# A decoder's first expert mixture with SiLU as one activation on 800 columns, and its recurrence with the loops written out

### Which function is being tuned?

```python
def _L0_attn_ref(x, decay, Wr, br, Wg, bg, Wo, bo, ln_w, ln_b):
    decay_factor = jax.nn.sigmoid(decay)
    one_minus = 1.0 - decay_factor
    z = jax.nn.sigmoid(jnp.einsum('bld,ed->ble', x, Wg) + bg)
    def step(h, inp):
        x_t, z_t = inp
        pred_x = h @ Wr.T + br
        error = x_t - pred_x
        h_new = decay_factor * h + one_minus * (z_t * error)
        return (h_new, h_new)
    _, ys = jax.lax.scan(step, h0, (x_t_first, z_t_first))      # 100 steps
    ...

def _L0_ffn_ref(...):                  # 1600 tokens, 8 experts, inner width 256
    scores = jax.nn.softmax(flat @ router_weight.T + router_bias, axis=-1)
    topk_w, topk_idx = jax.lax.top_k(scores, 2)
    gu = jnp.einsum('th,ehn->ten', flat, gate_up_proj) + gate_up_bias
    gate = jnp.minimum(gu[..., :I], 7.0)
    up = jnp.clip(gu[..., I:], -7.0, 7.0)
    glu = gate * jax.nn.sigmoid(gate * 1.702)
    act = (up + 1.0) * glu
    down = jnp.einsum('tei,eih->teh', act, down_proj) + down_bias
    ...                                # the two chosen experts, weighted, are summed
```

### What was edited?

In the mixture ScalarE computes SiLU of 1.702 x gate in one activation on both units of an expert (800 columns), which replaces the sigmoid (400 columns) and GpSimd's multiplication. That yields 1.702 times the wanted value, so `w_down` is divided by 1.702 once, by ScalarE in the routing stage. VectorE clips up and joins with 800 columns at a time, and the tiles of gate, up and glu are doubled. In the recurrence the loops of TensorE and VectorE become 99 steps of straight code with constant addresses and counts.

```diff
 def recurrence(...):
-            with pe.Fori(0, (L - 2) // 2) as i:
-                predict(2 * i + 1, 1)
-                predict(2 * i + 2, 0)
-            predict(L - 1, 1)
+            for t in range(1, L):
+                predict(t, t % 2)
...
-            with dve.Fori(0, EARLY) as i:
-                step(2 * i + 1, 1)
-                step(2 * i + 2, 0)
-            dve.wait_ge(s_late, 6)
-            with dve.Fori(EARLY, (L - 2) // 2) as i:
-                step(2 * i + 1, 1)
-                step(2 * i + 2, 0)
-            step(L - 1, 1)
+            for t in range(1, L):
+                if t == 2 * EARLY + 1:
+                    dve.wait_ge(s_late, 6)
+                step(t, t % 2)
...
 def route(...):
+            if not pair_softmax:
+                flat = w_down[:, :, :, :].rearrange("p e a d -> p (e a d)")
+                act.activation(flat, flat, ACT.Copy, scale=1.0 / STEEP).then_inc(s_high, 1)
...
 def experts(...):
-                pe.wait_ge(s_hid, U * g + chunks * (e + 1))
+                pe.wait_ge(s_hid, E * g + e + 1 if gated else U * g + chunks * (e + 1))
...
             def _(act):
                 def group(g):
-                    for u in range(U):
-                        if u % 2 == 0:
-                            take_shares(act, g, u // 2)
-                        act.wait_ge(s_mm, U * g + u + 1)
-                        if not first(g, u, 2):
-                            act.wait_ge(s_hid, U * g + u - 1)
-                        act.activation(up[:, u % 2, :], banks[:, 2 * (u % 2) + 1, 0:N], ACT.Identity, ...)
-                        act.wait_ge(s_gate, U * g + u + 1)
-                        act.activation(sig[:, u % 2, :], gate[:, u % 2, :], ACT.Sigmoid, scale=1.702).then_inc(s_sig, 1)
+                    for e in range(E):
+                        take_shares(act, g, e)
+                        if not first(g, e, 2):
+                            act.wait_ge(s_hid, E * g + e - 1)
+                        for j in range(2):
+                            act.wait_ge(s_mm, U * g + 2 * e + j + 1)
+                            act.activation(up[e % 2][:, j, :], banks[:, 2 * j + 1, 0:N], ACT.Identity, ...)
+                        act.wait_ge(s_gate, U * g + 2 * e + 2)
+                        act.activation(glu[e % 2][:, :, :], gate[e % 2][:, :, :], ACT.Silu, scale=STEEP).then_inc(s_glu, 1)
...
             def _(pool):
                 def group(g):
-                    for u in range(U):
-                        pool.wait_ge(s_sig, U * g + u + 1)
-                        pool.tensor_tensor(glu[:, u % 2, :], gate[:, u % 2, :], sig[:, u % 2, :], ALU.mult).then_inc(s_glu, 1)
-                        if u % 2 and u != 5 and (u >= 5 or not first(g)):
-                            add_up(pool, *lagged(g, u // 2 - LAG))
+                    for e in range(E):
+                        if e != LAG and (e > LAG or not first(g)):
+                            add_up(pool, *lagged(g, e - LAG))
...
             def _(dve):
+                    def clip_up(e):
+                        dve.wait_ge(s_up, U * g + 2 * e + 2)
+                        dve.tensor_scalar(up[e % 2][:, :, :], up[e % 2][:, :, :], 7.0, -7.0, ALU.min,
+                                          ALU.max).then_inc(s_clip, 1)
...
-                    for u in range(U):
-                        clip(u)
-                        if u:
-                            join(g, u - 1)
+                    for e in range(E):
+                        clip_gate(e, 0)
+                        if e:
+                            join(g, e - 1)
                         elif not first(g):
-                            join(g - 1, U - 1)
-                        if u % 2 and (u >= 2 * LAG or not first(g)):
-                            weigh(dve, *lagged(g, u // 2 - LAG))
+                            join(g - 1, E - 1)
+                        clip_gate(e, 1)
+                        clip_up(e)
+                        if e >= LAG or not first(g):
+                            weigh(dve, *lagged(g, e - LAG))
```

More of the change, by code:

```diff
@@ L29 @@
 MASKED = -30000.0
+STEEP = 1.702
 def rows(c):
@@ L261, in step @@
                 dve.wait_ge(s_h, t)
-                dve.scalar_tensor_tensor(out=w[:, p, :], in0=hidden[:, bass.ds(t - 1, 1), :].rearrange("p t b -> p (t b)"),
+                dve.scalar_tensor_tensor(out=w[:, p, :], in0=hidden[:, t - 1, :],
                                          scalar=forget[:, 0:1],
-                                         in1=c[:, bass.ds(t, 1), :].rearrange("p t b -> p (t b)"),
+                                         in1=c[:, t, :],
                                          op0=ALU.mult, op1=ALU.add).then_inc(s_w, 1)
@@ L267, in step @@
                 dve.tensor_tensor(m[:, p, :], pred[:, p, 0:B],
-                                  z[:, bass.ds(t, 1), :].rearrange("p t b -> p (t b)"), ALU.mult).then_inc(s_m, 1)
+                                  z[:, t, :], ALU.mult).then_inc(s_m, 1)
                 dve.wait_ge(s_m, t + 1)
                 dve.wait_ge(s_w, t + 1)
-                dve.tensor_tensor(hidden[:, bass.ds(t, 1), :].rearrange("p t b -> p (t b)"), w[:, p, :], m[:, p, :],
-                                  ALU.add).then_inc(s_h, 1)
-            with dve.Fori(0, EARLY) as i:
-                step(2 * i + 1, 1)
-                step(2 * i + 2, 0)
-            dve.wait_ge(s_late, 6)
-            with dve.Fori(EARLY, (L - 2) // 2) as i:
-                step(2 * i + 1, 1)
-                step(2 * i + 2, 0)
-            step(L - 1, 1)
+                dve.tensor_tensor(hidden[:, t, :], w[:, p, :], m[:, p, :], ALU.add).then_inc(s_h, 1)
+            for t in range(1, L):
+                if t == 2 * EARLY + 1:
+                    dve.wait_ge(s_late, 6)
+                step(t, t % 2)
 def hidden_to_tokens(nc, k, hidden, y):
@@ L959, in _, with route @@
             add_out(B, 0, B - 1)
-def route(nc, tag, k, xT, router, router_row, parts, shareT, pair_softmax):
+def route(nc, tag, k, xT, router, router_row, parts, shareT, pair_softmax, w_down):
     with Net(nc) as n:
@@ L1216, in experts @@
         if gated:
-            gate, up, sig, glu = [n.sb(v, [D, 2, N]) for v in ("gate", "up", "sig", "glu")]
-            s_sig, s_clip, s_glu = n.sem("ge_sig"), n.sem("ge_clip"), n.sem("ge_glu")
+            gate, up, glu = [[n.sb(f"{v}{i}", [D, 2, N]) for i in range(2)] for v in ("gate", "up", "glu")]
+            s_clip, s_glu = n.sem("ge_clip"), n.sem("ge_glu")
             @block.scalar
@@ L1222, in group @@
                 def group(g):
-                    for u in range(U):
-                        if u % 2 == 0:
-                            take_shares(act, g, u // 2)
-                        act.wait_ge(s_mm, U * g + u + 1)
-                        if not first(g, u, 2):
-                            act.wait_ge(s_hid, U * g + u - 1)
-                        act.activation(up[:, u % 2, :], banks[:, 2 * (u % 2) + 1, 0:N], ACT.Identity,
-                                       bias=b_up[:, u // 2, 2 + u % 2:3 + u % 2]).then_inc(s_up, 1)
-                        act.wait_ge(s_gate, U * g + u + 1)
-                        act.activation(sig[:, u % 2, :], gate[:, u % 2, :], ACT.Sigmoid, scale=1.702).then_inc(s_sig, 1)
+                    for e in range(E):
[4 more added lines that the diff above has]
+                            act.wait_ge(s_mm, U * g + 2 * e + j + 1)
+                            act.activation(up[e % 2][:, j, :], banks[:, 2 * j + 1, 0:N], ACT.Identity,
+                                           bias=b_up[:, e, 2 + j:3 + j]).then_inc(s_up, 1)
+                        act.wait_ge(s_gate, U * g + 2 * e + 2)
+                        act.activation(glu[e % 2][:, :, :], gate[e % 2][:, :, :], ACT.Silu, scale=STEEP).then_inc(s_glu, 1)
                 groups(act, group)
@@ L1249, in group @@
                 def group(g):
[L1250 to L1262, removed]
+                    def clip_gate(e, j):
+                        dve.wait_ge(s_mm, U * g + 2 * e + j + 1)
+                        if j == 0 and not first(g, e, 2):
+                            dve.wait_ge(s_glu, E * g + e - 1)
+                        dve.tensor_scalar(gate[e % 2][:, j, :], banks[:, 2 * j, 0:N],
+                                          b_up[:, e, j:j + 1], 7.0, ALU.add, ALU.min).then_inc(s_gate, 1)
@@ L1263, in join @@
+                    def clip_up(e):
+                        dve.wait_ge(s_up, U * g + 2 * e + 2)
+                        dve.tensor_scalar(up[e % 2][:, :, :], up[e % 2][:, :, :], 7.0, -7.0, ALU.min,
+                                          ALU.max).then_inc(s_clip, 1)
+                    def join(g, e):
+                        dve.wait_ge(s_glu, E * g + e + 1)
+                        dve.wait_ge(s_clip, E * g + e + 1)
                         if not first(g, e, BUFS):
                             dve.wait_ge(s_down, E * g + e + 1 - BUFS)
```

(25 more changed lines are left out.)

### Where does the old version spend its time?

The page is one execution under the profiler, slowest core; times in us unless marked ns, Lnnn a source line. Parts: engine busy times, 40 slices in busy tenths (PEclk is TensorE's granted clock), DMA queues, the critical chain, the costliest instruction groups (busy, mean ns, idle before and its releaser), DMA issues. The chain is left out here.

```text
span 2831.9 us, 43328 instructions
## 1 busy us (share of the span) xinstructions
PE 2576.1 (91%) x13388; PEld 1790.0 (63%) x13388; DVE 1871.6 (66%) x3264; ACT 1325.4 (47%) x2183; POOL 1052.9 (37%) x643
## 2 busy tenths in 40 slices
PE   7769999999999999999999958858999999998797
PEld 6747777776767777777677746643445544543675
DVE  4576667776767667766767669977677667664312
ACT  0034545544444545544454435423665665665443
POOL 1015554455554555455555636603212211210211
PEclk6579999999999999999999969967999999999798
DMA  2020000000000000000000000005323323320000
GB/s 91 0 77 11 22 22 23 1 21 23 22 18 5 22 23 22 2 22 22 23 10 2 1 0 1 0 5 150 85 53 73 84 56 70 84 53 21 1 0 12
DMA packets 24528, 87.19 MB, mean 31 GB/s; under 512 B 8203, under 2 KB 10696, under 8 KB 23640
## 3 DMA queue, kind: packets, MB, share of 16 engines
q1 hardware_dynamic: 23920, 84.98, 11.6%
q10 hardware_dynamic: 432, 0.07, 0.0%
HBM read 48.61 MB, written 0.82 MB: 17 GB/s over the span
## 5 line engine op out<-in xcount | busy, mean ns | idle before, releaser
L795 POOL TENSOR_TENSOR acc<-acc,p 120x800 f32<-120x800 f32 (+1 forms) x320 | 607.9, 1900 | 585.0 <-ACT p L733 580.2
L647 PE MATMUL pvb<-p,ctxN 120*128 120x400 f32 (+1 forms) x1536 | 586.0, 503 | 11.1 <-issue 10.6
L862 DVE TENSOR_TENSOR p<-ring,krs 120x800 f32<-120x800 f32 (+1 forms) x384 | 379.1, 987 | 228.5 <-PE ring L637 218.2
L712 ACT ACTIVATE sq<-knb 121x512 f32<-121x512 f32 (+1 forms) x372 | 222.3, 597 | 588.9 <-PE knb L570 324.4
L1737 ACT ACTIVATE c_p<-c_ring 120x400 f32<-120x400 f32 (+1 forms) x768 | 344.6, 501 | 270.5 <-PE c_ring L1659 270.5
L733 ACT ACTIVATE p<-p,bias 120x800 f32<-120x800 f32 (+1 forms) x384 | 367.8, 958 | 150.1 <-DVE p L862 149.6
L647 PEld LDWEIGHTS pvb<-p,ctxN 120*128 120x128 f32 (+1 forms) x1536 | 289.4, 190 | 159.1 <-issue 14.9
L1849 DVE TENSOR_REDUCE c_mx<-c_aux 128x1 f32<-128x480 f32 (+3 forms) x624 | 358.2, 644 | 3.9 <-PE c_aux L1641 0.9
L635 PE MATMUL ring<-qp_high,ctx_high 128*120 128x400 f32 (+1 forms) x768 | 348.8, 454 | 5.3 <-DVE p L862 3.5
L1659 PE MATMUL c_ring<-c_qstack,c_kstack 97*120 97x400 f32 (+1 forms) x768 | 251.0, 408 | 23.7 <-ACT c_p L1737 16.1
L637 PE MATMUL ring<-qp_high,ctx_low 128*120 128x400 f32 (+1 forms) x768 | 265.9, 346 | 0.0
(11 more groups left out here) (249 smaller groups left out, 4059.9 us busy)
## 6 DMA issues: line engine op xcount, KB each, us to landing
c_kstack<-c_khigh SPq DMA_DIRECT2D x128, 180.5 KB, 3.8
ctx_in<-in_ctxT SPq DMA_DIRECT2D x16, 722.0 KB, 4.3
c_ctxT<-in_ctxT SPq DMA_DIRECT2D x16, 722.0 KB, 4.1
c_kstack<-c_klow SPq DMA_DIRECT2D x64, 180.5 KB, 3.8
ctxN<-in_ctxN SPq DMA_DIRECT2D x16, 720.0 KB
w_up<-in_w_up SPq DMA_DIRECT2D x2, 2048.0 KB
w_down<-in_w_down SPq DMA_DIRECT2D x1, 2048.0 KB
w_down<-in_w_down SPq DMA_DIRECT2D x1, 1024.0 KB
```

Source lines behind the costliest of these rows:

```text
L647: t = pe.matmul(pvb[:, a, 0:4 * L], ctxN[u][0:rows(c), c, :], p[s % 4][0:rows(c), a * 4 * L:(a + 1) * 4 * L], start=(c == 0), stop=(c == C ...
L795: pool.tensor_tensor(acc[half][0:r, :], acc[half][0:r, :], p[s % 4][0:r, :], ALU.add).then_inc(s_acc, 1)
L862: dve.tensor_tensor(p[s % 4][0:r, :].rearrange("p (a h l) -> p a h l", a=2, h=4), ring[0:r, 2 * (i % 2):2 * (i % 2) + 2, 0:4 * L].rearrang ...
```

### How long did it take before?

| | |
|---|---|
| median of 3 runs | 2833.78 us (2829.83 to 2836.03) |
| the profiled execution's own time | 2833.85 us |
| its span in the trace | 2831.9 us |
| recurrence, 36 to 80 us: busy TensorE / VectorE, granted clock | 38.57 / 20.89 us of 44, 0.50 |
| mixture, 1720 to 1758 us: busy TensorE / VectorE / ScalarE / GpSimd, granted clock | 31.49 / 36.59 / 20.58 / 26.44 us of 38, 1.00 |

### What was predicted before the run?

The prediction took the chain between VectorE and TensorE to bound the recurrence and VectorE the mixture. Their gains add: 2833.8 - 11 (recurrence) - 22 (mixture) = 2801 us, with 0 for routing; range 2788 to 2814 us.

### Faster or slower?

New time over old: 0.9766, so faster.

The changed kernel takes 2765.8 us (2761.75 to 2767.98) against 2832.01 us for the kernel before: the ratio is 0.9766, with a 95% interval of 0.9754 to 0.9778.

| stretch | before | after | difference | forecast |
|---|---|---|---|---|
| start to the first sum of the first cross-attention (holds the recurrence) | 287.2 | 264.0 | -23.2 | -11 |
| first to last sum of the first cross-attention | 1360.9 | 1349.1 | -11.8 | 0 |
| from there to the mixture's first product (holds the routing) | 34.1 | 34.1 | 0.0 | 0 |
| mixture, first product to end of the last sum | 160.8 | 127.1 | -33.7 | -22 |
| the rest | 989.0 | 991.6 | +2.7 | 0 |

What follows compares the result with a forecast made beforehand.

Steps and rivals of the forecast that it cites:

- Mixture: In the mixture, removing GpSimd's multiplications relieves VectorE, TensorE becomes the limit at about 4 us per expert: 22 us saved.
- its smaller waits: In the mixture, about 2 us of TensorE's smaller waits go, besides the 19.8 us before a unit's first product.
- Recurrence: In the recurrence, straight code shortens the loop-end gap; two steps take about 2.05 instead of 2.28 us: 11 us saved.
- That the clock would stay low: In the recurrence, TensorE's clock, 0.50 before, should stay low with 16-column matmuls; no separate time given.
- Routing: In the routing, scaling `w_down`, about 2 us, fits into the 6.68 us in which ScalarE waits: 0 us.
- reloads of ScalarE's tables: In the mixture, if SiLU's table lacked the other two functions: two loads of 1.28 us per expert; slower overall 0.03.
- a shortage of instructions in the straight code: In the recurrence, the written-out code gains nothing for want of instructions; part of the 2847 us way to slower, slower 0.03.
- The feared case: Mixture's ScalarE at 5.2 us per expert, 13 us over, and no gain from written-out code: 2847 us; chance of slower 0.03.

### Why was the prediction right in direction and too small by half?

The forecast of 2801 us (2788 to 2814) lay 33 us below the kernel before; the measured time is 2765.8 us, 66 us below (ratio 0.9766). The main cause of the outcome is the mixture, which went from 160.8 to 127.1 us; half of the gain came from elsewhere, 23.2 us from the recurrence and 11.8 us from a stage that the change does not edit. In the profiled execution 2.7 us were lost again behind the mixture (989.0 to 991.6 us); with GpSimd's multiplications put back beside the changed kernel that stretch took 988.7 us, so the loss isn't shown to belong to the change.

**Mixture: mechanism right, size off (22 forecast, 33.7 measured).** The forecast said that VectorE is the limit, that GpSimd's multiplications beside it make it slow, and that TensorE takes over. That is what happened: after the change TensorE is busy in all of three stretches of 30 us running. With SiLU alone, on 400 columns as before, the mixture took 134.4 us, 26.4 us less, and VectorE's busy time in it fell by 25.4 us, from 145.8 to 120.4. The other 7.3 us came with the 800-column instructions, in part because GpSimd's additions no longer fall on the clips of up. With the multiplications put back beside the changed kernel, on data that nobody uses, the mixture took 140.9 us, and the join 1481 instead of 985 ns; about 6 of these 13.8 us are one place where TensorE waited for a late sum of GpSimd. That GpSimd's multiplications slow VectorE's joins and clips is shown by this; in what way they do is shown by no row, and what the shorter chain from gate to join gained by itself was not measured.

One row was misread on the way: the join of 0.57 us that the forecast called alone ran beside a multiplication too, which started 0.18 us behind it. What tells the short joins (40, of 0.56 or 0.57 us) from the long ones (24, of 1.38 to 1.43 us) is which engine started first.

The size failed because one row was taken for the whole: TensorE's idle time before a unit's first product, 19.8 us, plus 2 for its smaller waits. Over the whole stage TensorE stood idle for 30.3 of 160.8 us and now for 4.0 of 127.1. The smaller waits were 3.8 us ahead of the down products, 5.9 us ahead of the transposes at the end of a group, and 0.9 us ahead of the spread of the shares. TensorE's busy time fell too, from 130.5 to 123.1 us. Some of that belongs to the pauses as well: in a run of products each lasts 0.34 us in its row, but the next starts after 0.18 us, so the row of the last one before a pause covers about 0.16 us of it. The forecast's own figure of about 4 us per expert would have given the size: 32 experts at 4 us are 128 us, 33 us less than before. In the steady stretch an expert takes TensorE 3.73 us (VectorE's gates start at 1712.32 and 1716.05 us), where it took 5.03 us before. VectorE's work fell to 3.2 us per expert (103.3 us of busy time over 32 experts), below the 3.5 to 4 us forecast.

**Recurrence: mechanism incomplete (11 forecast, 23.2 measured).** The forecast took away only the wait at the loop's end on VectorE, had two steps take 2.05 us with the matmul on `m` as the limit, and kept the distances inside an iteration: 0.29 us from the start of one `m` to its `hidden`, 0.32 us from `hidden` to the next `w`. But these operations also had addresses computed from the loop's counter. Written out they are 0.21 and 0.22 us apart, and two steps take 1.78 us. TensorE no longer waits for `m`: it is busy for 43.92 of 44 us, so 0.89 us per step is its own pace at the granted clock of 0.50, four passes, a pair of them every 0.44 or 0.45 us. VectorE's loops written out alone gave all of it (the last multiplication started at 101.8 us, with both at 101.6); TensorE's alone gave none (125.5 us, before 124.8). The loop and the computed addresses went together in these runs, so the share of each is told only by the distances above. That the clock would stay low was right.

**First cross-attention: missing from the forecast (0 forecast, 11.8 measured).** In the kernel before, TensorE runs six products behind the back edge of this stage's loop and then waits 1.5 to 1.9 us for something that no event shows; at one such edge the weight loads behind it went from about 0.18 to 0.33 us, and the granted clock is 0.89 in the 16 us around. The written-out recurrence moves all later code of TensorE. With TensorE's loop of the recurrence written out alone the stage took 1350.1 us, against 1360.9 before and 1349.1 with the whole change. With TensorE's code ahead of the stage left as it was (VectorE's loops alone written out, or SiLU alone) it took 1358.0 and 1363.3 us. With the loops kept and 247 TensorE instructions that do nothing put ahead of the stage, it took 1349.2 us; with 20 it took 1336.5 us, and those waits of TensorE disappeared. So in these runs the place of the loop in the instruction stream is the cause. Moves of 759 instructions (TensorE written out, counted from the program) and of 247 act alike (1350.1 and 1349.2 us); why they do, and what TensorE waits for behind the back edge, no row names.

**Routing: right.** The scaling of `w_down`, forecast at about 2 us within ScalarE's idle time, took 1.89 us, and the stretch of the routing kept its 34.1 us.

**Feared and not met:** reloads of ScalarE's tables between SiLU and the copies, and a shortage of instructions in the straight code. There is one table load of 1.3 us in the whole of the mixture's activations, and in the recurrence's straight code TensorE was busy for 43.92 of the 44 us looked at. The feared case was counted too high as well: 5.2 us per expert is about 5 us over the 5.03 us that an expert took before, and not 13, which counts from VectorE's 4.8 us of work.

### What carries over to other kernels?

Size a stage by the whole of the next engine's idle time in it, from the windows, and not by the one row with the longest wait; where two engines work on the same tiles, look for two lengths of one instruction and at which engine started first, since the longer one tells who slows it (here joins of 0.57 and 1.42 us). Before loops with constant trip counts on small operations are kept, look at the start-to-start distances inside an iteration too, and not only at the loop's end: here they shrank by 0.08 and 0.10 us once loop and computed addresses were gone. And when code is added or taken away ahead of a long loop, expect its back edges to cost more or less than before (here the same loop took 1336.5 to 1363.3 us): compare the waits without a releaser behind them, and try a few idle instructions.

### What did the runs show of the hardware that was not expected?

- 20 TensorE instructions that do nothing made the kernel 22.5 us faster (0.9917, 0.9901 to 0.9934), nearly as much as the written-out loops of VectorE (24.6 us).
- 247 of them cost 26 us, about 0.1 us each: the first sum of the cross-attention moved from 287.2 to 313.6 us.
- A VectorE operation on 128x16 in a loop, with an address from its counter, stood 0.08 to 0.10 us later behind its forerunner than one in straight code with a constant address.
- In the kernel before, joins that started while GpSimd was at work took 1.38 to 1.43 us, and those that started ahead of its multiplication 0.56 or 0.57 us, though by the rows the two then ran side by side.
